# Slot tables built from BF16 one-hots, each value split into two small whole numbers

## The chip, the cores and the metric

The kernel runs on 1 core of one Trainium2 chip. The metric is the device time of one execution in microseconds (us), the median of several runs; less is better.

## The reference, cut to what matters

A graph of 6250 nodes with 256 channels goes through four blocks: graph attention, a mixture of 8 experts of which each node takes its 2 best (top-k), a graph convolution with gates, and a second layer of 8 experts of which each node takes its best one (argmax). For the change only the routing of the two expert layers matters:

```python
top_vals, top_idx = jax.lax.top_k(logits, K)          # K = 2, first expert layer
assign = jnp.argmax(probs, axis=-1)                   # second expert layer
```

The kernel doesn't run every expert on every node. It gives each choice (a node and an expert) a slot, sorted by expert into tiles of 128 slots, and runs each tile through its one expert.

## The kernel before, in words

The program is a sequence of stages, each an `nc.Block()` in which the engines get their own streams; at the end of a block all engines meet. For each of the two expert layers four blocks follow one another: routing, `slots` (L1714 and after), which works out for each choice the slot it goes to; `slot_tables` (L1625), which turns that list around; and the tiles (`mixture_tiles`, `routed_tiles`), which fetch the rows of each tile through the table.

`slot_tables` is what the change touches. Input are one or two lists `slot_of` (two for the mixture, one for the routed layer) that give each of 49 blocks of 128 nodes (NX = 49) the slot of each node. Output are `node_at` and `back_at`, [128, tiles] in whole numbers: for slot s = 128 * h + l the node that sits there is at partition l, column h. The mixture has T1 = 106 tiles, the routed layer T2 = 56. The turning around is done by products of one-hots on TensorE: for each pair of a block b and a list k (98 pairs for the mixture, 49 for the routed layer) VectorE writes `low_hot` [128 nodes, 128], which has the node's number plus one (`value`) at the column of the slot's low 7 bits (L1684), and `high_hot` [128 nodes, tiles], which has a 1 at the column of the slot's high bits (L1686). TensorE adds up the product of the two over all pairs in one PSUM bank `table` (L1669). All of it is FP32. Four pairs of buffers go round (DEEP = 4): VectorE waits on `hot_used` before it writes a buffer again, TensorE on `hot_ready` for both one-hots of its pair.

Ahead of the loop VectorE splits the slots in low and high part (L1676 to L1679, four operations for each list), and GpSimd writes `value` and `aside` with iota (L1660, L1662). Behind the loop VectorE copies the table from PSUM to `found` (L1689) and makes the two outputs with nine more small operations (L1690 to L1700). These operations ahead of and behind the loop are chained: `link` makes VectorE wait for each before the next. The queue of SP issues loads in the same block (L1655): the 16 expert weights of the mixture, for instance, which the tile stage needs.

The next block starts when all engines are through. Its first work is GpSimd's indirect fetch of rows through `node_at` (L1851 for the mixture, L2642 for the routed layer), after which TensorE begins with its first transposes.

Of the kernel before, what the change touches and what calls it, by code (L numbers as in the profile page):

```python
# [20 lines left out]
BF16 = mybir.dt.bfloat16  # L21
I32 = mybir.dt.int32
I16 = mybir.dt.int16
ALU = mybir.AluOpType
# [3 lines left out]
P = 128  # L28
# [5 lines left out]
NB = 50  # L34
# [67 lines left out]
def chained(engine, sem, start=0):  # L102

    count = [start]

    def link(instruction):
        count[0] += 1
        instruction.then_inc(sem, 1)
        engine.wait_ge(sem, count[0])

    return link
# [1513 lines left out]
def slot_tables(nc, st, name, slot_of, tiles, node_at, back_at, iota_free, loads, loaded):  # L1625

    DEEP = 4
    with ExitStack() as ctx:  # L1630
        def sb(what, shape, dt=F32):
            return ctx.enter_context(nc.sbuf_tensor(f"{name}_{what}", shape, dt))

        picks = len(slot_of)
        value = sb("value", [P, picks, NB])
        aside = sb("aside", [P, tiles])
        part = sb("part", [P, NB], I32)
        low, high = sb("low", [P, picks, NB]), sb("high", [P, picks, NB])
        low_hot = sb("low_hot", [P, DEEP, P])
        high_hot = sb("high_hot", [P, DEEP, tiles])  # L1640
        found = sb("found", [P, tiles])
        used = sb("used", [P, tiles])
        second = sb("second", [P, tiles])
        moved = sb("moved", [P, tiles])
        table = ctx.enter_context(nc.psum_tensor(f"{name}_table", [P, 512], F32))
        made = st.sem(f"{name}_made")
        chain = st.sem(f"{name}_chain")
        hot_ready = st.sem(f"{name}_hot_ready")
        hot_used = st.sem(f"{name}_hot_used")
        pairs = [(b, k) for b in range(NX) for k in range(picks)]  # L1650
        with nc.Block() as block:
            @block.sync
            def _(sp):
                for to, of in loads:
                    sp.dma_start(to, of, allow_slow_non_contiguous=True).then_inc(loaded, 16)  # L1655

            @block.gpsimd
            def _(pool):
                for k in range(picks):
                    nc.gpsimd.iota(value[:, k, :], pattern=[[P, NB]], base=1 + k * NB * P, channel_multiplier=1,  # L1660
                                   allow_small_or_imprecise_dtypes=True).then_inc(made, 1)
                nc.gpsimd.iota(aside[:], pattern=[[P, tiles]], base=picks * NB * P, channel_multiplier=1,  # L1662
                               allow_small_or_imprecise_dtypes=True).then_inc(made, 1)

            @block.tensor
            def _(pe):
                for n in range(len(pairs)):
                    pe.wait_ge(hot_ready, 2 * n + 2)
                    nc.tensor.matmul(table[:, 0:tiles], low_hot[:, n % DEEP, :], high_hot[:, n % DEEP, :],  # L1669
                                     start=(n == 0), stop=(n == len(pairs) - 1)).then_inc(hot_used, 1)  # L1670

            @block.vector
            def _(dve):
                link = chained(dve, chain)
                for k, slot in enumerate(slot_of):
                    link(nc.vector.tensor_scalar(part[:], slot[:], P - 1, None, ALU.bitwise_and))  # L1676
                    link(nc.vector.tensor_copy(low[:, k, :], part[:]))
                    link(nc.vector.tensor_scalar(part[:], slot[:], 7, None, ALU.arith_shift_right))
                    link(nc.vector.tensor_copy(high[:, k, :], part[:]))  # L1679
                dve.wait_ge(made, picks + 1)  # L1680
                for n, (b, k) in enumerate(pairs):
                    if n >= DEEP:
                        dve.wait_ge(hot_used, n - DEEP + 1)
                    nc.vector.tensor_scalar(low_hot[:, n % DEEP, :], iota_free[:], low[:, k, b:b + 1], value[:, k, b:b + 1],  # L1684
                                            ALU.is_equal, ALU.mult).then_inc(hot_ready, 1)
                    nc.vector.tensor_scalar(high_hot[:, n % DEEP, :], iota_free[:, 0:tiles], high[:, k, b:b + 1], None,  # L1686
                                            ALU.is_equal).then_inc(hot_ready, 1)
                dve.wait_ge(hot_used, len(pairs))
                link(nc.vector.tensor_copy(found[:], table[:, 0:tiles]))  # L1689
                link(nc.vector.tensor_scalar(used[:], found[:], 0.0, None, ALU.is_gt))  # L1690
                link(nc.vector.scalar_tensor_tensor(out=moved[:], in0=found[:], scalar=-1.0, in1=aside[:],
                                                    op0=ALU.add, op1=ALU.subtract))
                link(nc.vector.tensor_tensor(moved[:], moved[:], used[:], ALU.mult))
                link(nc.vector.tensor_tensor(moved[:], moved[:], aside[:], ALU.add))
                link(nc.vector.tensor_copy(back_at[:], moved[:]))
                link(nc.vector.tensor_scalar(second[:], found[:], float(NB * P), None, ALU.is_gt))
                link(nc.vector.scalar_tensor_tensor(out=second[:], in0=second[:], scalar=-float(NB * P), in1=found[:],
                                                    op0=ALU.mult, op1=ALU.add))
                link(nc.vector.tensor_scalar(second[:], second[:], -1.0, 0.0, ALU.add, ALU.max))
                link(nc.vector.tensor_copy(node_at[:], second[:]))  # L1700
# [1098 lines left out]
def build(nc, a, out):  # L2799
# [72 lines left out]
    with ExitStack() as ctx:  # L2872
# [3 lines left out]
        with ExitStack() as ffn:  # L2876
            scatter, gather = ([sb(ffn, f"{kind}{k}", [P, NB], I32) for k in range(2)] for kind in ("scatter", "gather"))
            expert_of = sb(ffn, "expert_of", [1, T1], I32)
            node_at, back_at = sb(ffn, "node_at", [P, T1], I32), sb(ffn, "back_at", [P, T1], I32)
            gamma, beta = sb(ffn, "gamma", [P, DC]), sb(ffn, "beta", [P, DC])  # L2880
            w1, b1, w2, b2 = (a[f"L0_ffn_{n}"] for n in ("W1", "b1", "W2", "b2"))
            width = w1.shape[2]
            weights = (sb(ffn, "mixture_w1", [P, EX, DC, width]), sb(ffn, "mixture_w2", [P, EX, width // P, D]),
                       sb(ffn, "mixture_b1", [P, width // P, EX]), sb(ffn, "mixture_b2", [P, EX, D]))
            loads = [(weights[0][:, e, :, :], w1[e].rearrange("(c p) h -> p c h", p=P)) for e in range(EX)]
            loads += [(weights[1][:, e, :, :], w2[e].rearrange("(c p) d -> p c d", p=P)) for e in range(EX)]
            loads += [(weights[3][:].rearrange("p e n -> p (e n)"),
                       b2.rearrange("e n -> (e n)").unsqueeze(0).to_broadcast([P, EX * D]))]
            loads += [(weights[2][:, c, :], b1[:, c * P:(c + 1) * P].rearrange("e p -> p e")) for c in range(width // P)]
            loaded = st.sem("mixture_weights_loaded")  # L2890
            loads += [(to[:], of.rearrange("(c p) -> p c", p=P)) for to, of in ((gamma, a["L0_ffn_gamma"]), (beta, a["L0_ffn_beta"]))]
            slots(nc, st, "mixture_slots", pick, scatter, gather, expert_of, ones, iota_part, before, T1)
            slot_tables(nc, st, "mixture_tables", scatter, T1, node_at, back_at, iota_free, loads, loaded)
            mixture_tiles(nc, st, rows_dram[0], y_dram, expert_of, node_at, back_at, weights, loaded, gamma, beta, ident)
# [4 lines left out]
        with ExitStack() as edges:  # L2899
# [26 lines left out]
        stores = [(bd_sb[:].rearrange("p e n -> p (e n)"), bd.rearrange("e n -> (e n)").unsqueeze(0).to_broadcast([P, EX * D])),  # L2926
                  (share_dram.rearrange("(p b) a -> p (b a)", p=P), routed_share[:, 0:NX])]
        slot_tables(nc, st, "routed_tables", [slot], T2, node_at, back_at, iota_free, stores, moved)
        routed_tiles(nc, st, rows_dram[1], share_dram, out, expert_of, node_at, back_at, w1_sb, b1_sb, wd_sb, bd_sb, fetched,
                     moved, ident, xn)  # L2930
# [18 lines left out]
```

## Time and profile before

| what | us |
|---|---|
| median of 3 runs | 5583.39 |
| lowest and highest run | 5578.36 and 5587.77 |
| the profiled execution's own time | 5573.82 |
| span of the profiled execution | 5571.7 |

The span is what the trace covers, from the first to the last instruction; the 2.1 us beside it lie around the program. The profiled execution was 9.6 us faster than the median of the runs, so differences are worked out within it and then added to the median. Of the span VectorE (DVE) was busy 70%, TensorE (PE) 66%, GpSimd (POOL) 47%, ScalarE (ACT) 36%. Such shares are an average over very different stages; the two blocks of `slot_tables` are about 48 us and 26 us of the whole.

### The profile page before, as it was taken

To read this page: it belongs to the slowest core of one execution; us is meant where nothing else is said; L and a number is where in the kernel's file an instruction comes from. 1 tells how busy PE (TensorE), PEld (TensorE's weight loads), DVE (VectorE), ACT (ScalarE), POOL (GpSimd) and SP (SyncE) were. 2 spreads that over 40 slices of the span, in tenths; PEclk is the share of its full clock that TensorE was granted. 3 is DMA by queue.
4 is the path that set the end of the run, shared out by engine and by line. 5 is a ranking of instruction groups with operands and counts; after the bars stand their busy time and mean duration, and the time that the engine had idled before them with its cause. 6 is when DMAs were issued, how large, how long until landed. Compare 5 with 4: busy or idle time off the path is not lost. (4 is left out here: it accounts for less than half of the span.)

```text
span 5571.7 us, 68116 instructions
## 1 busy us (share of the span) xinstructions
PE 3672.6 (66%) x15970; PEld 2711.9 (49%) x15971; DVE 3876.5 (70%) x5862; ACT 2006.2 (36%) x7777; POOL 2634.9 (47%) x2633
## 2 busy tenths in 40 slices
PE   4455057366666666666666656277995655897998
PEld 2233056244444444444444444166995655334887
DVE  6988689588888888888888866586334799603111
ACT  1111000355555555555555534152552100231332
POOL 0000348777777777777777755522663300001332
PEclk9777555688888888888888866588997577898999
DMA  3000301688888888888888897453224100500111
GB/s 105 34 35 35 115 26 45 221 241 241 241 241 240 241 241 241 241 241 241 241 242 240 238 176 175 147 163 98 71 70 141 52 0 0 161 0 29 48 51 32
DMA packets 366121, 785.96 MB, mean 141 GB/s; under 512 B 66083, under 2 KB 211537, under 8 KB 365518
## 3 DMA queue, kind: packets, MB, share of 16 engines
q0 software_dynamic: 187264, 597.05, 38.9%
q1 hardware_dynamic: 178774, 187.93, 9.9%
q8 instruction: 36, 0.59, 0.0%
q14 instruction: 47, 0.39, 0.0%
HBM read 639.63 MB, written 146.06 MB: 141 GB/s over the span
## 5 line engine op out<-in xcount | busy, mean ns | idle before, releaser
L1040 POOL DMA_INDIRECT at_kv<-kv_table,at_index x1920 | 1814.4, 945 | 672.6 <-issue 545.6
L1073 PE MATMUL at_sums<-at_weighted,ident 128*128 128x264 f32 x3840 | 1337.8, 507 | 877.8 <-DVE at_weighted L1181 877.8
L1073 PEld LDWEIGHTS at_sums<-at_weighted,ident 128*128 128x128 f32 x3840 | 891.9, 243 | 1293.4 <-DVE at_weighted L1181 1081.5
L1125 ACT ACTIVATE at_state<-at_state,at_fade 128x33 f32<-128x33 f32 x3840 | 870.6, 310 | 141.7 <-DVE at_state L1191 141.7
L1162 DVE TENSOR_TENSOR at_product<-at_kv,at_query 128x1024 f32<-128x1024 f32 x480 | 585.8, 1220 | 306.2 <-DMA at_kv<-kv_table,at_index 302.0
L1169 DVE TENSOR_REDUCE at_score<-at_product 128x32 f32<-128x1056 f32 x480 | 601.4, 1253 | 49.4
L1181 DVE TENSOR_TENSOR at_weighted<-at_kv,at_power 128x1056 f32<-128x1056 f32 x480 | 598.1, 1246 | 0.1
L1064 PE MATMUL at_query<-q_all,ident 128*128 x960 | 360.6, 465 | 88.8 <-PEq L893 76.8
L1116 ACT ACTIVATE at_power<-at_gap 128x32 f32<-128x32 f32 x480 | 96.5, 201 | 871.6 <-DVE at_gap L1175 871.6
L1751 POOL IOTA routed_slots_node<- 128x50 f32 x1 | 0.2, 173 | 666.3 <-ACTq L1748 666.3
L1064 PEld LDWEIGHTS at_query<-q_all,ident 128*128 128x128 f32 x960 | 240.7, 251 | 152.0 <-issue 89.7
L2313 PE MATMUL neighbours_table<-neighbours_heavy,neighbours_low 125*128 125x150 bf16 x1650 | 180.1, 298 | 141.1 <-DVE neighbours_heavy L2350 141.1
L2705 PE MATMUL rt_ph<-rt_xt,routed_w 128*128 128x256 f32 x896 | 230.2, 385 | 29.3 <-ACT xn L2729 28.3
L524 POOL IOTA row_no<- 128x50 f32 x1 | 0.2, 185 | 523.9 <-ACTq L521 523.9
L2313 PEld LDWEIGHTS neighbours_table<-neighbours_heavy,neighbours_low 125*128 125x128 bf16 x1650 | 174.7, 133 | 146.6 <-issue 146.6
L418 DVE TENSOR_TENSOR so_keys<-so_keys 128x1024 f32<-128x1024 f32 x171 | 209.5, 1225 | 26.5 <-ACT so_keys L487 21.2
L2695 PE MATMUL rt_py<-routed_wd,xn 128*128 x896 | 220.8, 379 | 0.0
L1926 DVE TENSOR_TENSOR mx_y<-mx_py,mixture_b 128x256 f32<-128x256 f32 x106 | 45.0, 424 | 247.3 <-PE mx_py L1971 247.3
L1960 PEld LDWEIGHTS mx_ph<-mx_xt,mx_w_at 128*128 128x128 f32 x1696 | 207.9, 194 | 5.9 <-issue 0.2
L1960 PE MATMUL mx_ph<-mx_xt,mx_w_at 128*128 128x128 f32 x1696 | 208.8, 277 | 0.0
L419 DVE TENSOR_TENSOR so_keys<-so_keys 128x1024 f32<-128x1024 f32 x171 | 208.2, 1218 | 0.0
L1191 DVE TENSOR_TENSOR at_state<-at_state,at_sums 128x264 f32<-128x264 f32 x480 | 202.3, 421 | 4.9 <-ACT at_state L1125 4.9
(580 smaller groups left out, 6211.8 us busy)
## 6 DMA issues: line engine op xcount, KB each, us to landing
part_states<-at_state SPq DMA_DIRECT2D x480, 136.0 KB, 3.5
at_kv<-kv_table,at_index POOLq DMA_INDIRECT x1920, 4.0
kv_table<-qkv_kv SPq DMA_DIRECT2D x50, 260.0 KB, 2.1
xn<-mixture_y SPq DMA_DIRECT2D x12, 896.0 KB, 8.9
mixture_w<-in_L_ffn_W SPq DMA_DIRECT2D x16, 512.0 KB, 8.7
routed_wd<-in_L_ffn_Wd SPq DMA_DIRECT2D x8, 1024.0 KB, 11.8
extra_states<-at_empty SPq DMA_DIRECT2D x1, 6800.0 KB, 36.7
jr_more<-extra_states SPq DMA_DIRECT2D x7, 952.0 KB, 6.7
```

The costliest lines, as they stand in the source:

```text
L418: nc.vector.tensor_tensor(to[:, :, 0, :], *pair, ALU.min).then_inc(exchanged, 1)
L1040: nc.gpsimd.indirect_dma_start(kv[:, u, j, :], None, kv_dram, bass.IndirectOffsetOnAxis(ap=index[:, u, j:j + 1], axis=0)).then_inc(gathere ...
L1064: nc.tensor.matmul(query[:, u % 2, 0:D], ident[:], q_all[:, bass.ds(block_no, 1), :].rearrange("p a d -> p (a d)"), start=True, stop=True) ...
L1073: last = nc.tensor.matmul(to, ident[:], weighted[:, u % RING, j, :], start=(j == 0), stop=(j == QUAD - 1))
L1125: last = nc.scalar.activation(state[:, u % SLOTS, at], state[:, (u - 1) % SLOTS, at], ACT.Copy, scale=fade[:, u % RING, h:h + 1])
L1162: nc.vector.tensor_tensor(product[:, :, :, 0:HD], kv[:, u % RING, :, 0:D].rearrange("p j (h d) -> p j h d", h=HEADS), query[:, v, 0:D].uns ...
L1169: nc.vector.tensor_reduce(score[:, v, 0:QUAD, :].rearrange("p j h -> p (j h)"), product[:].rearrange("p j h d -> p (j h) d"), AX.X, ALU.ad ...
L1181: nc.vector.tensor_tensor(weighted[:, u % RING, :, :].rearrange("p j (h d) -> p j h d", h=HEADS), kv[:, u % RING, :, KW:KVW].rearrange("p ...
L1960: last = nc.tensor.matmul(ph[:, k, hc // 2, hc % 2 * P:(hc % 2 + 1) * P], w1_at[:, k, c, hc * P:(hc + 1) * P], xt[:, k, c * P:(c + 1) * P] ...
L2313: last = nc.tensor.matmul(table[:, 0:WIDE], low[:, u, t, :], heavy[:, u, t, :, :].rearrange("p v n -> p (v n)"), start=False, stop=False)
L2695: last = nc.tensor.matmul(py[:, u % 2, k, 0:D], hidden[:, hc, k * P:(k + 1) * P], wd_sb[:, bass.ds(experts[k], 1), hc, :].rearrange("p a d ...
L2705: last = nc.tensor.matmul(ph[:, hc % PH, 0:2 * P], w1_sb[:, c, hc * P:(hc + 1) * P], xt[:, u % 2, c, :], start=(c == 0), stop=(c == DC - 1))
```

## The change

Each value is written as value_high * 128 + value_low, both whole numbers under 128, which BF16 holds exactly. `low_hot` is now a plain one-hot in BF16 without a value. `high_hot` holds two tables side by side, [128, 2, tiles] in BF16: one with `value_low` at the column of the high bits, one with `value_high`. One BF16 matmul of 2 * tiles columns takes the place of the FP32 matmul of `tiles` columns, and VectorE puts the two halves of the table together in FP32. The numbers 0 to 127 that the one-hots are compared with are kept in BF16 (`numbers`).

```diff
--- before.py
+++ after.py
@@ -1633,11 +1633,14 @@
 
         picks = len(slot_of)
         value = sb("value", [P, picks, NB])
+        split = sb("split", [P, NB], I32)
+        value_low, value_high = sb("value_low", [P, picks, NB]), sb("value_high", [P, picks, NB])
+        numbers = sb("numbers", [P, P], BF16)
         aside = sb("aside", [P, tiles])
         part = sb("part", [P, NB], I32)
         low, high = sb("low", [P, picks, NB]), sb("high", [P, picks, NB])
-        low_hot = sb("low_hot", [P, DEEP, P])
-        high_hot = sb("high_hot", [P, DEEP, tiles])
+        low_hot = sb("low_hot", [P, DEEP, P], BF16)
+        high_hot = sb("high_hot", [P, DEEP, 2, tiles], BF16)
         found = sb("found", [P, tiles])
         used = sb("used", [P, tiles])
         second = sb("second", [P, tiles])
@@ -1665,8 +1668,9 @@
             @block.tensor
             def _(pe):
                 for n in range(len(pairs)):
-                    pe.wait_ge(hot_ready, 2 * n + 2)
-                    nc.tensor.matmul(table[:, 0:tiles], low_hot[:, n % DEEP, :], high_hot[:, n % DEEP, :],
+                    pe.wait_ge(hot_ready, 3 * n + 3)
+                    nc.tensor.matmul(table[:, 0:2 * tiles], low_hot[:, n % DEEP, :],
+                                     high_hot[:, n % DEEP, :, :].rearrange("p v n -> p (v n)"),
                                      start=(n == 0), stop=(n == len(pairs) - 1)).then_inc(hot_used, 1)
 
             @block.vector
@@ -1677,16 +1681,26 @@
                     link(nc.vector.tensor_copy(low[:, k, :], part[:]))
                     link(nc.vector.tensor_scalar(part[:], slot[:], 7, None, ALU.arith_shift_right))
                     link(nc.vector.tensor_copy(high[:, k, :], part[:]))
+                link(nc.vector.tensor_copy(numbers[:], iota_free[:]))
                 dve.wait_ge(made, picks + 1)
+                for k in range(picks):
+                    link(nc.vector.tensor_copy(split[:], value[:, k, :]))
+                    link(nc.vector.tensor_scalar(split[:], split[:], P - 1, None, ALU.bitwise_and))
+                    link(nc.vector.tensor_copy(value_low[:, k, :], split[:]))
+                    link(nc.vector.tensor_tensor(value_high[:, k, :], value[:, k, :], value_low[:, k, :], ALU.subtract))
+                    link(nc.vector.tensor_scalar(value_high[:, k, :], value_high[:, k, :], 1.0 / P, None, ALU.mult))
                 for n, (b, k) in enumerate(pairs):
                     if n >= DEEP:
                         dve.wait_ge(hot_used, n - DEEP + 1)
-                    nc.vector.tensor_scalar(low_hot[:, n % DEEP, :], iota_free[:], low[:, k, b:b + 1], value[:, k, b:b + 1],
-                                            ALU.is_equal, ALU.mult).then_inc(hot_ready, 1)
-                    nc.vector.tensor_scalar(high_hot[:, n % DEEP, :], iota_free[:, 0:tiles], high[:, k, b:b + 1], None,
+                    nc.vector.tensor_scalar(low_hot[:, n % DEEP, :], numbers[:], low[:, k, b:b + 1], None,
                                             ALU.is_equal).then_inc(hot_ready, 1)
+                    for v, of in enumerate((value_low, value_high)):
+                        nc.vector.tensor_scalar(high_hot[:, n % DEEP, v, :], numbers[:, 0:tiles], high[:, k, b:b + 1], of[:, k, b:b + 1],
+                                                ALU.is_equal, ALU.mult).then_inc(hot_ready, 1)
                 dve.wait_ge(hot_used, len(pairs))
-                link(nc.vector.tensor_copy(found[:], table[:, 0:tiles]))
+                link(nc.vector.tensor_copy(used[:], table[:, 0:tiles]))
+                link(nc.vector.scalar_tensor_tensor(out=found[:], in0=table[:, tiles:2 * tiles], scalar=float(P), in1=used[:],
+                                                    op0=ALU.mult, op1=ALU.add))
                 link(nc.vector.tensor_scalar(used[:], found[:], 0.0, None, ALU.is_gt))
                 link(nc.vector.scalar_tensor_tensor(out=moved[:], in0=found[:], scalar=-1.0, in1=aside[:],
                                                     op0=ALU.add, op1=ALU.subtract))
```

## Rows read from the trace of the kernel before

**Rows 1.** The page: the span.

```profile
span 5571.7 us, 68116 instructions
```

**Rows 2.** Windows: us; PE, PEld, DVE, ACT, POOL busy; PE clock, DMA share, GB/s.

```profile
3796.90:3845.60 48.70, 43.26 (x196) 31.01 (x196) 47.35 (x214) 0.00 (x0) 0.49 (x3) 0.91 0.62 195
...
3827.00:3830.00 3.00, 3.00 (x15) 1.99 (x15) 3.00 (x15) 0.00 (x0) 0.00 (x0) 1.00 0.49 4
```

**Rows 3.** Groups of instructions, 3775 to 3860 us: busy us, mean ns | idle before.

```profile
L1669 PE MATMUL mixture_tables_table<-mixture_tables_high_hot,mixture_tables_low_hot 128*128 128x106 f32 x196 | 43.3, 331 | 16.6 <-DVE mixture_tables_high_hot L1686 16.6
L1684 DVE TENSOR_SCALAR mixture_tables_low_hot<-iota_free,mixture_tables_low,mixture_tables_value 128x128 f32<-128x128 f32 x98 | 32.5, 332 | 0.0
...
L1686 DVE TENSOR_SCALAR mixture_tables_high_hot<-iota_free,mixture_tables_high 128x106 f32<-128x106 f32 x98 | 25.5, 261 | 0.0
```

**Rows 4.** Timeline of VectorE at both ends of the mixture's loop, then GpSimd.

```profile
3798.96 0.34 DVE L1684 TENSOR_SCALAR mixture_tables_low_hot<-iota_free,mixture_tables_low,mixture_tables_value 128x128 f32<-128x128 f32 x1
...
3841.77 0.33 DVE L1684 TENSOR_SCALAR mixture_tables_low_hot<-iota_free,mixture_tables_low,mixture_tables_value 128x128 f32<-128x128 f32 x1
3842.02 0.26 DVE L1686 TENSOR_SCALAR mixture_tables_high_hot<-iota_free,mixture_tables_high 128x106 f32<-128x106 f32 x1
3842.85 0.27 DVE L1689 COPY mixture_tables_found<-mixture_tables_table 128x106 f32<-128x106 f32 x1 [0.56 <-PE mixture_tables_table L1669]
3843.15 0.22 DVE L1690 TENSOR_SCALAR mixture_tables_used<-mixture_tables_found 128x106 f32<-128x106 f32 x1
...
3846.75 0.96 POOL L1851 DMA_INDIRECT mx_rows<-mixture_rows,node_at  x1 [49.21 <-SPq L1845]
```

**Rows 5.** Timeline of VectorE at both ends of the routed layer's loop.

```profile
5090.24 0.35 DVE L1684 TENSOR_SCALAR routed_tables_low_hot<-iota_free,routed_tables_low,routed_tables_value 128x128 f32<-128x128 f32 x1
...
5110.30 0.35 DVE L1684 TENSOR_SCALAR routed_tables_low_hot<-iota_free,routed_tables_low,routed_tables_value 128x128 f32<-128x128 f32 x1
5110.56 0.25 DVE L1686 TENSOR_SCALAR routed_tables_high_hot<-iota_free,routed_tables_high 128x56 f32<-128x56 f32 x1
5112.00 0.22 DVE L1689 COPY routed_tables_found<-routed_tables_table 128x56 f32<-128x56 f32 x1 [1.20 <-PE routed_tables_table L1669]
```

**Rows 6.** Timeline: 63 TENSOR_SCALARs in a row with one pointer, first start and total.

```profile
942.47 12.97 DVE L952 TENSOR_SCALAR edge_masks<-iota_free,part_sorted_size 128x128 bf16<-128x128 f32 x63
```

**Rows 7.** Groups of VectorE elsewhere in the program: count | busy us, mean ns.

```profile
L2569 DVE TENSOR_SCALAR xn<-x,mean,rstd 128x256 f32<-128x256 f32 x49 | 16.1, 404 | 0.1
L940 DVE TENSOR_TENSOR el_low_hot<-el_numbers,el_col_low 128x3328 bf16<-128x3328 bf16 x62 | 117.3, 1891 | 7.6 <-PE el_table L923 6.4
L1162 DVE TENSOR_TENSOR at_product<-at_kv,at_query 128x1024 f32<-128x1024 f32 x480 | 585.8, 1220 | 306.2 <-DMA at_kv<-kv_table,at_index 302.0
L1782 DVE TENSOR_SCALAR mixture_slots_count<-mixture_slots_upto 128x8 f32<-128x8 f32 x1 | 0.2, 171 | 0.0
```

**Rows 8.** Timeline of single chained operations of VectorE: start us, us.

```profile
678.93 0.22 DVE L712 CAST pa_ones_half<-ones 128x128 bf16<-128x128 f32 x1
679.19 0.29 DVE L713 TENSOR_TENSOR pa_less_half<-before,ones 128x128 bf16<-128x128 f32 x1
...
3791.36 0.21 DVE L1799 TENSOR_TENSOR mixture_slots_slot<-mixture_slots_slot,mixture_slots_moved 128x50 f32<-128x50 f32 x1
3791.61 0.19 DVE L1800 CAST scatter<-mixture_slots_slot 128x50 int32<-128x50 f32 x1
```

**Rows 9.** Groups of TensorE with BF16 operands, and a weight load.

```profile
L2313 PE MATMUL neighbours_table<-neighbours_heavy,neighbours_low 125*128 125x150 bf16 x1650 | 180.1, 298 | 141.1 <-DVE neighbours_heavy L2350 141.1
...
L2313 PEld LDWEIGHTS neighbours_table<-neighbours_heavy,neighbours_low 125*128 125x128 bf16 x1650 | 174.7, 133 | 146.6 <-issue 146.6
```

**Rows 10.** Windows around the starts of the two tile stages, columns as in rows 2.

```profile
5100.00:5112.00 12.00, 11.96 (x57) 11.79 (x56) 10.80 (x52) 0.00 (x0) 0.00 (x0) 0.50 0.00 1
...
3855.00:3856.00 1.00, 1.00 (x7) 1.00 (x7) 0.69 (x1) 0.90 (x4) 0.00 (x0) 0.50 0.21 70
...
3857.00:3858.00 1.00, 1.00 (x10) 0.97 (x9) 0.00 (x0) 0.73 (x4) 0.00 (x0) 1.00 0.00 0
```

## The prediction

> **What bounds the kernel now.** I read the page first: the span is 5571.7 us [rows 1]. Averages over it say little here, since the change touches two short blocks only, so I went on to the windows of these blocks. In the mixture's block (48.7 us) VectorE is busy 47.35 us and TensorE 43.26 us, GpSimd and ScalarE hardly at all [rows 2]. Two engines that are both nearly full: which one sets the pace has to be read from waits. The groups of instructions answer it: ahead of the 98 `low_hot` and the 98 `high_hot` VectorE was idle for 0.0 us, so it never stood in the wait for a free buffer [rows 3]. The timeline says the same: the pairs follow one another from the first start at 3798.96 to the last at 3841.77 us, that is 42.81 / 97 = 0.441 us for each [rows 4], of which `low_hot` takes 0.25 us from start to start and `high_hot` the other 0.19. TensorE keeps up with that, in FP32 with two passes for each product (196 records for 98 pairs) [rows 3]; only its last product is waited for, 0.56 us [rows 4]. In the routed layer's block a pair takes (5110.30 - 5090.24) / 48 = 0.418 us, 0.26 for `low_hot` and 0.16 for `high_hot`; here TensorE lies a little behind at the end, and VectorE waits 1.20 us for it [rows 5]. **So VectorE's instructions set the length of both blocks**, and nothing hides it: the loads of the expert weights in the same block are through by 3827 us (4 GB/s from there on) [rows 2], 18 us before the tables are, and GpSimd's first fetch of the next block comes 1.1 us after the end of this one at 3845.6, its wait put down to the block's end [rows 2, 4].
>
> **What the change costs on that path, part by part.**
>
> *The operations in the loop.* Removed for each pair: one `low_hot` with two pointers (`low` and `value` are read per partition) and one `high_hot` with one pointer. Added: one `low_hot` with one pointer, and two `high_hot` with two pointers, all BF16 in and out. No row shows a TENSOR_SCALAR from BF16 to BF16, so I bound each.
> First the price of a column in FP32, for the same form with two pointers: 404 ns at 256 columns and 332 at 128 make 0.56 ns a column [rows 3, 7], so 0.072 us for 128 columns, 0.059 for 106, 0.031 for 56. Then the start-to-start time with one pointer at 128 columns: 63 in 12.97 us, less some 0.1 for the last one's end, make 0.205 us [rows 6]; without columns 0.133. With two pointers it is 0.255 (between 0.25 and 0.26) [rows 4, 5]; without columns 0.183. A second pointer thus costs 0.05 us, however many columns there are.
> - Upper bound, BF16 no faster than FP32: `low_hot` 0.205, each `high_hot` 0.255 less the missing columns, 0.243 for 106 and 0.215 for 56. A pair takes 0.691 us in the mixture and 0.635 in the routed layer.
> - Lower bound, columns cost nothing: 0.133 + 2 * 0.183 = 0.499 us in both.
> - Taken: a column at half the price. The nearest row for that is another operation: TENSOR_TENSOR at 1024 FP32 columns takes 1220 ns, at 3328 BF16 columns 1891 ns [rows 7], so 1.19 against 0.57 ns a column, starts included. That gives 0.169 + 2 * 0.213 = 0.595 us and 0.169 + 2 * 0.199 = 0.567 us.
>
> Against 0.441 and 0.418 that is 0.154 us more for each of 98 pairs and 0.149 us more for each of 49: 15.1 + 7.3 = **22.4 us**. By the upper bound it is 24.5 + 10.6 = 35.1 us, by the lower 5.7 + 4.0 = 9.7 us. The third instruction costs more than narrower columns give, because most of each instruction's time isn't columns.
> The Trainium skill ("VectorE: DVE Perf Modes", section "The perf-mode tier table") has `tensor_scalar` at four BF16 elements a cycle in place of two of FP32; with that page's 0.96 GHz an estimate by it is 33 ns for 128 columns, and the loops' sum would again be some 22 us. The same page ("Rules for kernel authors") says to minimize the count of operations, which speaks against this change; the 0.133 us without columns agrees.
>
> *TensorE in the loop.* One BF16 product of 212 or 112 columns takes the place of two FP32 passes. The nearest BF16 product has 150 columns, 298 ns, with a weight load of 133 ns beside it [rows 9]; scaled up to 212 columns that is 0.42 us at most, under 0.499, so TensorE doesn't set the pace at either bound. What it saves is not on the path, save the wait for its last product: 0.56 us in the mixture stays about that, 1.20 in the routed layer falls to some 0.55, **-0.65 us**.
>
> *The waits.* VectorE's wait on `hot_used` stays one for each pair, and TensorE, faster than before, releases earlier. TensorE's wait is for three instructions now; behind it only the next product is queued. No DMA is moved and no queue of SP or GpSimd is passed; SP's loads in these blocks wait for nothing.
>
> *Ahead of the loop.* `numbers` is one cast of 128 columns in each block; such a cast is followed by the next after 0.26 us [rows 8], 0.52 us for both. Splitting `value` takes five chained operations on 50 columns for each of three lists, from start to start 0.25 us for the TENSOR_TENSOR and some 0.225 for the others [rows 8], 1.15 us for a list, **3.45 us** in all. GpSimd works 0.49 us in the whole block [rows 2], beside VectorE's splitting of the slots, so `value` is there and the wait on `made` costs nothing.
>
> *Behind the loop.* The copy of the table stays, and one SCALAR_TENSOR_TENSOR comes in: as much as the copy, 0.30 us for 106 columns from start to start [rows 4], and by its 0.22 us about 0.25 for 56 [rows 5]. **0.55 us.** VectorE works alone there.
>
> *The stages behind.* Both tile stages begin later by the sum and are otherwise the same. TensorE does less work in the loops, so its granted clock could be lower behind them; but the routed loop already has 0.50 of full speed, and the mixture's tiles, too, run at 0.50 up to 3856 us and at 1.00 from 3857 on [rows 10], that is, 1.2 and then 2.4 GHz. There is no lead to lose but a microsecond or two by where the clock rises; I take 0 and keep 2 us either way.
>
> Sum: 22.4 - 0.65 + 0.52 + 3.45 + 0.55 = **26.3 us** slower; bounds 13.6 and 39.0. Against the profiled execution's 5573.82 us that is 5600.1. That execution was 9.6 us under the median of the runs, 5583.39, and the forecast is given against the median: **5609.7 us**, 0.47% slower.
>
> **The rivals.**
> - *BF16 brings nothing to VectorE's columns.* For it: no row shows the form. Against it: TENSOR_TENSOR halves its columns' price [rows 7]. Then the upper bound holds, +39.0 us, 5622.
> - *Columns nearly free.* Then +13.6 us, 5597. For it: at the halved price the columns are 0.016 to 0.036 us of instructions of some 0.2 us, so little is left to go. Against it: no row has a column for less than that price.
> - *Faster: an instruction's fixed part falls.* It decides in the loop on VectorE. Before, the loops take 98 * 0.441 + 49 * 0.418 = 63.7 us; less the 3.9 us around them, 59.8 us is left for 147 pairs, 0.407 us a pair, or 0.136 us an instruction. Below that the change wins. For it: the smallest TENSOR_SCALAR without pointers, 8 columns wide, takes 171 ns [rows 7], of which some 0.07 overlaps with the next start (0.26 long, 0.19 apart [rows 4]), so about 0.10 us apart; if pointers and columns both cost nothing in BF16, a pair takes 0.30 us, and the sum is 147 * 0.30 - 63.7 + 3.9 = -15.7 us, 5568. Against it: the pointers stay FP32, and a pointer costs the same 0.05 us at 106 and 128 columns. The Trainium skill ("VectorE: DVE Perf Modes", section on the TRN2 errata) gives 58 cycles and the columns by the mode's factor as an instruction's time: by it three BF16 instructions would take an estimated 0.27 us, on this rival's side. The trace speaks against it: by that formula an FP32 one of 128 columns would take 0.127 us, and it takes 0.205 [rows 6].
> - *No change that can be measured: the tables are hidden, or TensorE had set the pace after all.* Then 5583. Against it: 0.0 us of idle time on VectorE in the loop [rows 3], and no load that outlasts the block [rows 2].
>
> **How the numbers follow.** A measurement of this kernel can tell some 0.2%, 11 us, from no change. My case with the halved columns has a chance of 0.69; BF16 for nothing 0.15; columns nearly free 0.06 and still slower by over 11 us, though near it, so that I put a third of it with the next; no change 0.07; faster 0.03. Hence slower 0.88, within 0.2% 0.09, faster 0.03. The range goes from the lower bound less a few us of the runs' own spread (5578 to 5588) to the upper bound: 5594 to 5625. Left out are the cases of no change and of a gain, and a little at both ends.
>
> **What the profile would show.** The loops' VectorE groups idle 0.0 still, with three starts a pair: `low_hot` 0.17, each `high_hot` 0.21 apart; the mixture's block about 18 us longer, the routed one 8 us. TensorE with 98 and 49 products in place of 196 and 98, idle between them. The prediction is wrong if VectorE's pair takes under 0.41 us, if it waits on `hot_used`, or if the tile stages change by more than 2 us.

## The result, and the profile after

| | us |
|---|---|
| before, median of 6 runs | 5583.26 |
| changed, median of 6 runs (lowest to highest) | 5610.0 (5608.46 to 5612.08) |
| ratio, 95% interval | 1.0049 [1.0037, 1.0061] |

The change costs 26.7 us, half a per cent. The profiled executions alone would tell another number: their spans are 5571.7 and 5610.0 us, 38.3 us apart. Where that difference lies is read from TensorE's timeline: the first product of `slots`, just ahead of each of the two changed blocks, and the first transpose of the tiles behind it. First the kernel before, then the changed one:

```profile
3779.90 1.70 PE L1760 MATMUL mixture_slots_ps<-mixture_slots_both,ones 128*128 128x400 f32 x2 [13.47 <-DVE mixture_slots_both L1772]
...
3849.62 0.66 PE L1950 MATMUL mx_px<-ident,mx_rows 128*128 128x128 f32 x2 [6.81 <-DMA mx_rows<-mixture_rows,node_at]
...
5075.20 1.04 PE L1760 MATMUL routed_slots_ps<-routed_slots_both,ones 128*128 128x400 f32 x1 [8.22 <-DVE routed_slots_both L1774]
...
5120.51 0.88 PE L2686 MATMUL rt_px<-ident,xn 128*128 128x128 f32 x3 [8.54 <-DMA xn<-routed_rows,routed_node_at]
```

```profile
3791.07 1.70 PE L1774 MATMUL mixture_slots_ps<-mixture_slots_both,ones 128*128 128x400 f32 x2 [13.19 <-DVE mixture_slots_both L1786]
...
3878.82 0.66 PE L1964 MATMUL mx_px<-ident,mx_rows 128*128 128x128 f32 x2 [7.05 <-DMA mx_rows<-mixture_rows,node_at]
...
5104.20 1.04 PE L1774 MATMUL routed_slots_ps<-routed_slots_both,ones 128*128 128x400 f32 x1 [8.22 <-DVE routed_slots_both L1788]
...
5157.97 1.09 PE L2700 MATMUL rt_px<-ident,xn 128*128 128x128 f32 x4 [8.93 <-DMA xn<-routed_rows,routed_node_at]
```

The changed execution comes 11.2 us late to the first of these, ahead of anything that was changed; that much the two executions differ by themselves. The mixture's stretch grew from 69.7 to 87.8 us, by 18.0, and the routed layer's from 45.3 to 53.8, by 8.5. Together 26.5 us: the whole of the difference of the medians. From here on every kernel is read by these two stretches and by the time of a pair in the loop.

The groups of the changed kernel (mixture first, then the routed layer), to be set beside [rows 3]:

```profile
L1672 PE MATMUL mixture_tables_table<-mixture_tables_high_hot,mixture_tables_low_hot 128*128 128x212 bf16 x98 | 35.2, 359 | 42.4 <-DVE mixture_tables_high_hot L1698 42.4
L1698 DVE TENSOR_SCALAR mixture_tables_high_hot<-mixture_tables_numbers,mixture_tables_high,mixture_tables_value_low 128x106 bf16<-128x106 bf16 x98 | 29.2, 298 | 0.0
L1698 DVE TENSOR_SCALAR mixture_tables_high_hot<-mixture_tables_numbers,mixture_tables_high,ixture_tables_value_high 128x106 bf16<-128x106 bf16 x98 | 29.1, 297 | 0.0
L1695 DVE TENSOR_SCALAR mixture_tables_low_hot<-mixture_tables_numbers,mixture_tables_low 128x128 bf16<-128x128 bf16 x98 | 23.3, 238 | 0.0
...
L1672 PE MATMUL routed_tables_table<-routed_tables_high_hot,routed_tables_low_hot 128*128 128x112 bf16 x49 | 13.5, 275 | 28.3 <-DVE routed_tables_high_hot L1698 28.3
```

VectorE still never waits, now with three groups in place of two; TensorE waits for VectorE's last one-hot, in each pair. One instruction of VectorE became shorter (238 ns for `low_hot` in place of 332), the others not: 297 ns for 106 BF16 columns with two pointers against 261 for 106 FP32 columns with one. VectorE's timeline, ahead of the mixture's loop, at both ends of it, and behind it, answers to [rows 4]:

```profile
3810.13 0.23 DVE L1684 CAST mixture_tables_numbers<-iota_free 128x128 bf16<-128x128 f32 x1
...
3812.46 0.19 DVE L1691 TENSOR_SCALAR ixture_tables_value_high<-ixture_tables_value_high 128x50 f32<-128x50 f32 x1
3812.68 0.25 DVE L1695 TENSOR_SCALAR mixture_tables_low_hot<-mixture_tables_numbers,mixture_tables_low 128x128 bf16<-128x128 bf16 x1
...
3870.68 0.24 DVE L1695 TENSOR_SCALAR mixture_tables_low_hot<-mixture_tables_numbers,mixture_tables_low 128x128 bf16<-128x128 bf16 x1
...
3870.84 0.30 DVE L1698 TENSOR_SCALAR mixture_tables_high_hot<-mixture_tables_numbers,mixture_tables_high,mixture_tables_value_low 128x106 bf16<-128x106 bf16 x1
3871.06 0.30 DVE L1698 TENSOR_SCALAR mixture_tables_high_hot<-mixture_tables_numbers,mixture_tables_high,ixture_tables_value_high 128x106 bf16<-128x106 bf16 x1
...
3871.81 0.27 DVE L1701 COPY mixture_tables_used<-mixture_tables_table 128x106 f32<-128x106 f32 x1 [0.45 <-PE mixture_tables_table L1672]
3872.11 0.27 DVE L1702 SCALAR_TENSOR_TENSOR mixture_tables_found<-mixture_tables_table,mixture_tables_used 128x106 f32<-128x106 f32 x1
3872.41 0.22 DVE L1704 TENSOR_SCALAR mixture_tables_used<-mixture_tables_found 128x106 f32<-128x106 f32 x1
```

A pair takes (3870.68 - 3812.68) / 97 = 0.598 us, 0.16 from `low_hot` to the next start and 0.22 for each `high_hot`. Ahead of the loop stand 2.55 us that were not there, behind it 0.30. The same in the routed layer, beside [rows 5]:

```profile
5120.65 0.25 DVE L1695 TENSOR_SCALAR routed_tables_low_hot<-routed_tables_numbers,routed_tables_low 128x128 bf16<-128x128 bf16 x1
...
5148.06 0.23 DVE L1695 TENSOR_SCALAR routed_tables_low_hot<-routed_tables_numbers,routed_tables_low 128x128 bf16<-128x128 bf16 x1
...
5149.08 0.22 DVE L1701 COPY routed_tables_used<-routed_tables_table 128x56 f32<-128x56 f32 x1 [0.37 <-PE routed_tables_table L1672]
```

That is 27.41 / 48 = 0.571 us a pair, and the wait for TensorE's last product is 0.37 us, where it was 1.20.

The windows of the changed kernel over the loop's end and the start of the tiles, with columns as in [rows 2]:

```profile
3840.00:3870.00 30.00, 18.07 (x51) 5.22 (x50) 30.00 (x152) 0.00 (x0) 0.00 (x0) 0.50 0.00 1
...
3880.00:3885.00 5.00, 4.85 (x23) 4.78 (x24) 0.57 (x1) 3.40 (x9) 2.68 (x3) 0.50 0.37 105
3885.00:3886.00 1.00, 1.00 (x8) 1.00 (x8) 0.12 (x1) 0.33 (x2) 0.00 (x0) 0.68 0.03 8
3886.00:3887.00 1.00, 1.00 (x10) 1.00 (x10) 0.00 (x0) 0.71 (x3) 0.00 (x0) 1.00 0.00 0
```

TensorE, with its pauses between products, was granted 0.50 (1.2 GHz) in the loop. In the tiles the clock rises 7 us after their first transpose, as it did before [rows 10]; the mixture's tiles lost nothing.

### The profile page after: what moved, and what is told of

It is laid out like the page before. It is cut to its first block and busy times, and to the rows that moved or that the text cites. A ratio compares the mean times of both kernels' runs of the same rounds, so it can differ in the third digit from the quotient of the medians.

```text
span 5610.0 us, 67987 instructions
## 1 busy us (share of the span) xinstructions
PE 3663.1 (65%) x15822; PEld 2687.5 (48%) x15824; DVE 3904.8 (70%) x6028; ACT 2006.7 (36%) x7777; POOL 2636.4 (47%) x2633
```

## The experiments

The theory under test: VectorE's count of instructions, each with a fixed part that BF16 doesn't touch, sets the length of the loops; what TensorE saves is off the path. The times below stand against runs of the kernel before on the same chip. Their median was 5578.22 us for four of the experiments (FP32 `numbers`, the fourth instruction, the second pointer, and seven pairs in 4 instructions) and 5574.12 us for the other four; the differences to those are what is compared. The changed kernel was not run again beside them: its 26.7 us come from the table above.

**The width of a column.** `numbers` stays FP32.

```diff
-        numbers = sb("numbers", [P, P], BF16)
+        numbers = sb("numbers", [P, P])
```

> The changed kernel, but the numbers that the one-hots are compared with stay FP32; the one-hots that VectorE writes are BF16 as before, so only the width of what it reads changes. Theory (a column costs half as much with BF16 at both ends): a pair goes from 0.598 us to about 0.69 us in the mixture and from 0.573 to about 0.635 in the routed layer, 98 x 0.09 + 49 x 0.06 = 12 us more than the changed kernel, some 5622 us. Rival (columns cost nothing to speak of, or what counts is the width of what is written): no change, 5610 us, pairs as in the changed kernel.

Measured: 5617.48 us, 1.0069 [1.0053, 1.0084], 39.3 us more than the kernel before, so some 12.5 us more than the changed kernel's 26.7. The intervals of the two ratios overlap; the loop decides it. Its timeline, first and last pair of the mixture:

```profile
3809.08 0.29 DVE L1695 TENSOR_SCALAR mixture_tables_low_hot<-mixture_tables_numbers,mixture_tables_low 128x128 bf16<-128x128 f32 x1
...
3875.53 0.30 DVE L1695 TENSOR_SCALAR mixture_tables_low_hot<-mixture_tables_numbers,mixture_tables_low 128x128 bf16<-128x128 f32 x1
3875.73 0.35 DVE L1698 TENSOR_SCALAR mixture_tables_high_hot<-mixture_tables_numbers,mixture_tables_high,mixture_tables_value_low 128x106 bf16<-128x106 f32 x1
3875.97 0.35 DVE L1698 TENSOR_SCALAR mixture_tables_high_hot<-mixture_tables_numbers,mixture_tables_high,ixture_tables_value_high 128x106 bf16<-128x106 f32 x1
```

0.685 us a pair, and 0.633 in the routed layer (expected 0.69 and 0.635); the two stretches are 11.5 us longer than the changed kernel's. The 340 columns of a pair cost 0.087 us less with BF16 at both ends, 0.26 ns each, about half of the 0.56 ns that FP32 rows gave; FP32 on the reading side alone is enough to lose that. These pairs also stand where the prediction put its upper bound (0.691 and 0.635), which rests on [rows 6], a form that reads FP32 and writes BF16, too.

**One instruction more.** The high half is written once more, into a buffer that nothing reads.

```diff
+                    nc.vector.tensor_scalar(spare[:, n % DEEP, :], numbers[:, 0:tiles], high[:, k, b:b + 1], value_high[:, k, b:b + 1],
+                                            ALU.is_equal, ALU.mult).then_inc(hot_ready, 1)
```

> The changed kernel with a fourth instruction on VectorE for each pair: the high half of high_hot is written once more, into a spare buffer that nothing reads. Theory (VectorE's count of instructions sets the pace): each pair longer by one more such instruction, 0.217 us in the mixture and 0.205 in the routed layer, 21.3 + 10.0 = 31 us more, 5641 us. Rival (TensorE or the exchange between the engines sets the pace, and VectorE has time to spare): less than 5 us more, with idle time on VectorE falling instead.

Measured: 5637.13 us, 1.0105 [1.009, 1.0121], 58.9 us more than the kernel before, 32 more than the changed kernel. The timeline at the loop's two ends:

```profile
3807.63 0.25 DVE L1696 TENSOR_SCALAR mixture_tables_low_hot<-mixture_tables_numbers,mixture_tables_low 128x128 bf16<-128x128 bf16 x1
...
3886.81 0.25 DVE L1696 TENSOR_SCALAR mixture_tables_low_hot<-mixture_tables_numbers,mixture_tables_low 128x128 bf16<-128x128 bf16 x1
```

0.816 us a pair, 0.218 more than in the changed kernel; 0.775 in the routed layer, 0.204 more. The fourth instruction costs its full price in each pair: VectorE sets the pace and has nothing to spare. The rival falls.

**One pointer more.** `low_hot` is multiplied by a 1.0 that is read per partition.

```diff
-                    nc.vector.tensor_scalar(low_hot[:, n % DEEP, :], numbers[:], low[:, k, b:b + 1], None,
-                                            ALU.is_equal).then_inc(hot_ready, 1)
+                    nc.vector.tensor_scalar(low_hot[:, n % DEEP, :], numbers[:], low[:, k, b:b + 1], unit[:, 0:1],
+                                            ALU.is_equal, ALU.mult).then_inc(hot_ready, 1)
```

> The changed kernel, but low_hot is multiplied by a 1.0 that is read per partition: same count of instructions, one pointer more for each pair. Theory (a second pointer costs 0.05 us whatever the columns): pairs 0.65 and 0.625 us, 147 x 0.05 = 7.4 us more, 5617 us. Rival (the pointers' cost is hidden in BF16 or belongs to the FP32 form): pairs as in the changed kernel, 5610 us.

Measured: 5616.12 us, 1.0068 [1.0052, 1.0083], 37.9 us more than the kernel before, 11 more than the changed kernel, whose interval this one overlaps; its four runs reach from 5607.67 to 5617.24 us, so here, too, the loop decides. In the timeline the mixture's first and last `low_hot` are these:

```profile
3800.22 0.31 DVE L1697 TENSOR_SCALAR mixture_tables_low_hot<-mixture_tables_numbers,mixture_tables_low,mixture_tables_unit 128x128 bf16<-128x128 bf16 x1
...
3864.08 0.32 DVE L1697 TENSOR_SCALAR mixture_tables_low_hot<-mixture_tables_numbers,mixture_tables_low,mixture_tables_unit 128x128 bf16<-128x128 bf16 x1
```

0.658 us a pair, and (5144.51 - 5114.11) / 48 = 0.633 in the routed layer, both 0.06 more than without the pointer. A second pointer, together with the multiplication that reads it, costs 0.06 us in BF16, a little more than the 0.05 that the rows of the kernel before gave; the stretches grew by 9.3 us. What the pointer costs without the second operation was not tried.

**TensorE's work doubled, after and before.** In the changed kernel each BF16 product is issued twice, the second into a bank that nothing reads, and the buffers are released only behind the second; then the same in the kernel before, with its FP32 products. Each copy loads its weights again. The added product of the changed kernel:

```diff
+                    nc.tensor.matmul(again[:, 0:2 * tiles], low_hot[:, n % DEEP, :],
+                                     high_hot[:, n % DEEP, :, :].rearrange("p v n -> p (v n)"),
+                                     start=(n == 0), stop=(n == len(pairs) - 1)).then_inc(hot_used, 1)
```

> The changed kernel with each BF16 product issued twice, the second into a PSUM bank that nothing reads; VectorE's instructions are untouched. Theory (TensorE has time to spare in the changed loops and is on the path with its last product alone): pairs stay at 0.598 and 0.573 us, VectorE idle 0.0, the time within 2 us of the changed kernel's 5610 us. Rival (the exchange of products for buffers has a share in the pace): each pair longer by a good part of a product, 0.1 to 0.2 us, 15 to 30 us more.

Measured: 5600.67 us, 1.0046 [1.0031, 1.0062], 26.6 us more than the kernel before, as the changed kernel. VectorE's first operation of a pair and the added product in the mixture (ns min/median/max, first and last start):

```profile
L1699 DVE TENSOR_SCALAR mixture_tables_low_hot<-mixture_tables_numbers,mixture_tables_low x98: 235/245/254, 3808.0 to 3866.0; 128x128 bf16<-128x128 bf16 x98
L1676 PE MATMUL mixture_tables_again<-mixture_tables_high_hot,mixture_tables_low_hot x98: 382/383/386, 3808.9 to 3866.9; 128*128 128x212 bf16 x98
```

Pairs of (3866.0 - 3808.0) / 97 = 0.598 and, in the routed layer, 0.571 us, as in the changed kernel. A whole second product for each pair costs nothing, so TensorE has at least half of its time free there.

> The kernel before with each FP32 product issued twice, the second into a PSUM bank that nothing reads; VectorE's instructions are untouched. It shows how far TensorE was from setting the pace before the change. Theory (TensorE was nearly as full as VectorE, 0.44 us of work a pair in the mixture, so that its own saving by BF16 would have been worth nothing only because VectorE was just ahead): twice the work makes TensorE the pace, some 0.85 us a pair in both layers, 98 x 0.41 + 49 x 0.43 = 61 us more than the kernel before, and VectorE shows idle time on the released buffers. Rival (TensorE stretched its work to VectorE's pace and had half of its time free): less than 10 us more.

Measured: 5600.46 us, 1.0045 [1.003, 1.006], 26.3 us more than the kernel before, between the two expectations, and the two layers split: the mixture's stretch grew by 2.5 us, the routed layer's by 21.0. The windows of both loops, and VectorE's waits on released buffers in each (us in all, times, longest):

```profile
3813.00:3852.00 39.00, 39.00 (x351) 38.93 (x349) 37.89 (x170) 0.00 (x0) 0.00 (x0) 1.00 0.57 172
5098.00:5141.00 43.00, 41.90 (x196) 41.89 (x196) 24.95 (x101) 0.00 (x0) 0.00 (x0) 0.50 0.07 26
```

```profile
DVE mixture_tables_low_hot L1687 <- PE mixture_tables_table L1671: 0.9, 3, 0.3
```

```profile
DVE routed_tables_low_hot L1687 <- PE routed_tables_table L1671: 15.3, 44, 0.3
```

In the mixture, at a granted clock of 1.00 (2.4 GHz), twice the products go through at (3850.36 - 3805.89) / 97 = 0.458 us a pair, where one of each took 0.441: there the rival holds, and TensorE had about half of its time free before the change. In the routed layer, at 0.50 (1.2 GHz), a pair takes (5137.79 - 5098.54) / 48 = 0.818 us, so TensorE sets the pace, and one FP32 product of two passes takes it some 0.41 us, just what VectorE needed (0.418). There the theory holds.

What splits the layers is the clock. At the start of the mixture's loop it was still 0.50, and the products of 106 columns started 3807.88 - 3807.45 = 0.43 us apart there, hardly less than VectorE's 0.441; all three of VectorE's waits end by 3810.2 us, about when the clock rose. The window and two products:

```profile
3806.00:3809.00 3.00, 2.53 (x12) 2.53 (x13) 2.68 (x12) 0.00 (x0) 0.00 (x0) 0.50 1.03 401
...
3807.45 0.63 PE L1671 MATMUL mixture_tables_again<-mixture_tables_high_hot,mixture_tables_low_hot 128*128 128x106 f32 x2
3807.88 0.63 PE L1671 MATMUL mixture_tables_table<-mixture_tables_high_hot,mixture_tables_low_hot 128*128 128x106 f32 x2
```

**Two instructions in place of three.** One SCALAR_TENSOR_TENSOR writes both halves; the two values, in BF16, lie side by side in `halves`.

```diff
-                    for v, of in enumerate((value_low, value_high)):
-                        nc.vector.tensor_scalar(high_hot[:, n % DEEP, v, :], numbers[:, 0:tiles], high[:, k, b:b + 1], of[:, k, b:b + 1],
-                                                ALU.is_equal, ALU.mult).then_inc(hot_ready, 1)
+                    both = [P, 2, tiles]
+                    nc.vector.scalar_tensor_tensor(out=high_hot[:, n % DEEP, :, :], in0=numbers[:, 0:tiles].unsqueeze(1).to_broadcast(both),
+                                                   scalar=high[:, k, b:b + 1], in1=halves[:, k, b, :].unsqueeze(2).to_broadcast(both),
+                                                   op0=ALU.is_equal, op1=ALU.mult).then_inc(hot_ready, 1)
```

> The changed kernel, but both halves of high_hot come from one SCALAR_TENSOR_TENSOR over 2 x tiles columns (numbers compared with the high part, times the pair of values, broadcast): two instructions a pair in place of three, as many columns, two more small copies for each list ahead of the loop. Theory A (a fixed part is saved, and columns cost 1.04 ns as for FP32 TENSOR_TENSOR): pairs of 0.52 and 0.42 us, 13 us less than the changed kernel, still 13 us more than the kernel before. Theory B (columns at 0.52 ns as for BF16 TENSOR_TENSOR): pairs of 0.41 and 0.36 us, 27 us less than the changed kernel, equal to the kernel before. Rival (it is the columns and not the count of instructions that cost): no change or slower than the changed kernel.

Measured: 5585.97 us, 1.0022 [1.0013, 1.0032], 11.9 us more than the kernel before: theory A, which had 13. The instructions that read or write `high_hot`, one line for each layer (ns min/median/max, first and last start):

```profile
L1701 DVE SCALAR_TENSOR_TENSOR mixture_tables_high_hot<-mixture_tables_numbers,mixture_tables_high,mixture_tables_halves x98: 433/434/436, 3809.5 to 3859.2; 128x212 bf16<-128x212 bf16 x98
```

```profile
L1701 DVE SCALAR_TENSOR_TENSOR routed_tables_high_hot<-routed_tables_numbers,routed_tables_high,routed_tables_halves x49: 326/326/329, 5108.6 to 5128.2; 128x112 bf16<-128x112 bf16 x49
```

(434 - 326) / 100 = 1.08 ns a column: four times what columns cost in a TENSOR_SCALAR from BF16 to BF16 (the changed kernel's pairs differ by 0.027 us for 100 columns, 0.27 ns each), and still the one instruction is cheaper than the two (pairs of 0.512 and 0.410 us against 0.598 and 0.571). With 106 or 56 columns it is the count that weighs here.

**Seven pairs at once.** The same split, but 4 instructions write the one-hots of 7 pairs, against numbers and values that are broadcast; then 3, with one multiplication for both halves. In both, the seven pairs lie interleaved (G = 7 is the innermost dimension of the one-hots' buffers), the slots and values are BF16, and two sets of buffers go round in place of four. The instructions of the first of the two:

```diff
+                    wide = [P, tiles, G]
+                    nc.vector.tensor_tensor(plain[:, u], numbers[:, 0:tiles, :], high[:, k, of].unsqueeze(1).to_broadcast(wide),
+                                            ALU.is_equal).then_inc(plain_ready, 1)
+                    nc.vector.tensor_tensor(low_hot[:, u], numbers[:], low[:, k, of].unsqueeze(1).to_broadcast([P, P, G]),
+                                            ALU.is_equal).then_inc(hot_ready, 1)
...
+                    dve.wait_ge(plain_ready, n + 1)
+                    for v, by in enumerate((value_low, value_high)):
+                        nc.vector.tensor_tensor(high_hot[:, u, v], plain[:, u], by[:, k, of].unsqueeze(1).to_broadcast(wide),
+                                                ALU.mult).then_inc(hot_ready, 1)
```

> The same split and the same products in BF16, but VectorE writes the one-hots of 7 pairs with 4 instructions (TENSOR_TENSOR against broadcast numbers: low_hot, a plain high one-hot, and that times value_low and value_high) in place of 21. Theory (the fixed part of an instruction is what the change pays for): by 0.52 ns a column and some 0.14 us of fixed part, a batch of 7 takes about 2.2 us in the mixture and 1.65 us in the routed layer, a pair 0.31 and 0.23 us against 0.441 and 0.418 in the kernel before; with the split of value, the wider numbers and TensorE's last batch that is 98 x 0.13 + 49 x 0.18 - 7 = 14 us less than the kernel before, some 5569 us. Rival (columns cost more than that, or TensorE's weight loads with a stride of 7 elements set the pace): 0.4 us a pair or more, no gain over the kernel before, and VectorE waiting for the buffers.

Measured: 5568.06 us, 0.998 [0.9971, 0.9989], 10.2 us less than the kernel before, 4 short of the theory. A pair takes (3839.57 - 3808.30) / 13 / 7 = 0.344 us in the mixture and (5103.47 - 5094.07) / 6 / 7 = 0.224 in the routed layer. In the mixture a batch takes 2.41 us where 2.2 was expected, and VectorE waits 2.6 us for the last products. The timeline of that wait:

```profile
3841.68 0.13 PEld L1677 LDWEIGHTS mixture_tables_table<-mixture_tables_high_hot,mixture_tables_low_hot 128*128 128x128 bf16 x1 [0.17 <-issue]
3842.01 0.13 PEld L1677 LDWEIGHTS mixture_tables_table<-mixture_tables_high_hot,mixture_tables_low_hot 128*128 128x128 bf16 x1 [0.20 <-issue]
...
3843.87 0.27 DVE L1712 COPY mixture_tables_used<-mixture_tables_table 128x106 f32<-128x106 f32 x1 [2.60 <-PE mixture_tables_table L1677]
```

TensorE's weight loads come 0.33 us apart, 7 of them in 2.3 us: about as long as VectorE's batch. VectorE waits for a released buffer 6 times, 1.9 us in all, and TensorE's first load of a batch waits for VectorE, so the two engines share the pace there.

> The batched kernel with value_low and value_high multiplied in by one instruction over both halves: 3 instructions a batch in place of 4, the same columns. Theory (a fixed part of some 0.14 us is saved 21 times): 3 us less than the batched kernel, so some 13 us less than the kernel before. Rival (the wider broadcast costs its columns twice): 1484 and 784 columns at another 0.52 ns, 13 to 14 us more than the batched kernel, slower than the kernel before.

Measured: 5560.78 us, 0.9976 [0.9967, 0.9985], 13.3 us less than the kernel before. It beats both kernels. Against the batched one, the intervals overlap and the stretches are 0.4 us shorter in each layer, where 3 us in all were expected. The rival (dearer columns) falls; part of the saving went into waiting, as the mixture's waits show, first of the batched kernel, then of this one:

```profile
DVE mixture_tables_plain L1703 <- PE mixture_tables_table L1677: 1.9, 6, 0.5
```

```profile
DVE mixture_tables_plain L1703 <- PE mixture_tables_table L1677: 2.8, 11, 0.5
```

In the routed layer, where the profile shows no such wait of VectorE, the one instruction takes 0.53 us to the next start and the two took 0.60, so the fixed part of a TENSOR_TENSOR saved there is 0.07 us, not 0.14.

## Why the prediction held, and which of its steps did not

- *What bounds the loops.* That VectorE's instructions set the length was right: 0.0 us of idle time before and after, and a fourth instruction cost its full price. The step beside it failed: the prediction read TensorE's 43.26 us of 48.7 [rows 2] as nearly full, "Two engines that are both nearly full". With the FP32 products doubled the mixture's loop grew by 0.017 us a pair only; at a clock of 1.00 half of TensorE's time was free. The verdict on VectorE came from its idle time and not from TensorE's busy share, so the error cost nothing in the sum. In the routed layer, at 0.50, TensorE was really at the edge (0.41 us of 0.418).
- *The loops.* 22.4 us were forecast; measured 98 x 0.157 + 49 x 0.153 = 22.9 us. The halved column, taken from another operation's rows, held (0.598 and 0.571 us against 0.595 and 0.567), and the kernel with FP32 numbers stands at the upper bound. Inside, one size was off: a second pointer with its multiplication costs 0.06 us in place of 0.05. By the Trainium skill ("VectorE: DVE Perf Modes", section "The perf-mode tier table"), `tensor_scalar` handles four BF16 elements a cycle against two of FP32. The trace agrees: 0.26 ns a column less with BF16 `numbers` than with FP32 ones, about half of 0.56.
- *Ahead of and behind the loops.* 3.97 and 0.55 us forecast; measured 2.55 + 1.41 and 0.30 + 0.25.
- *TensorE's last product.* -0.65 us forecast; -0.83 in the routed layer, and -0.11 in the mixture, where none was expected: -0.94 in all.
- *The stages behind.* Taken as 0, with 2 us kept either way, right: in the mixture's tiles the clock rises 7 us after the first transpose in both kernels, and the stretches behind the two first transposes, up to the routed layer's `slots` and to the end, changed by -0.2 and +0.8 us.
- The sum of the measured terms is 26.5 us, as the two stretches show, beside 26.3 forecast and 26.7 between the medians. The errors of the loops (+0.5) and of the last product (-0.3) partly cancel, and that 5609.7 us met the median of 5610.0 so closely is luck too: the six runs of the kernel before alone spread over 9 us.
- *The rivals.* BF16 for nothing was run as such (FP32 `numbers`) and costs more than the change does. The instruction's fixed part did not fall in BF16: 0.16 us from start to start with one pointer and 128 columns is 0.13 without the columns, as in FP32 [rows 6]. The Trainium skill ("VectorE: DVE Perf Modes", section on the TRN2 errata) gives an instruction of VectorE from SBUF to SBUF 58 cycles beside its columns, by that page's 0.96 GHz an estimated 0.06 us, and itself measures some 150 cycles in place of the 58 for a single copy. The 58 cycles are not borne out here: 0.13 us with one pointer.

## What to carry to other kernels

Where one-hots are a hundred columns wide, an instruction of VectorE is mostly fixed part and pointers. Here the narrower columns gave back 0.02 to 0.03 us an instruction and a further instruction cost 0.20 to 0.22, so the narrower type could not pay for it; writing several one-hots with one instruction did pay. Judge a pace by who waits, not by who is busy: an engine that waits for nothing sets it, and an engine beside it that shows 90% busy can still have half of its time free, or nearly none at half the clock. To tell such a case, double the suspect's work.

## What the runs showed of the hardware

Not expected was how far TensorE's records stretch. One FP32 product's two passes show 331 ns each on average and fill the mixture's loop [rows 3], yet four passes fit into 0.458 us when they are issued, at the same granted clock of 1.00. At 0.50, in the routed layer, four passes of 56 columns need 0.818 us. And the doubled BF16 products, 0.36 and 0.38 us by the records, fit two into 0.598 us at 0.50.

The interleaved buffers of the batched kernels have a price on TensorE. Its products read weights and columns with a stride of 7 elements; those of the changed kernel, of the same shapes and type and also at 0.50, read them without gaps. First the changed kernel's products, then the batched kernel's, mixture and routed layer:

```profile
L1672 PE MATMUL mixture_tables_table<-mixture_tables_high_hot,mixture_tables_low_hot x98: 357/359/363, 3813.4 to 3871.4; 128*128 128x212 bf16 x98
...
L1672 PE MATMUL routed_tables_table<-routed_tables_high_hot,routed_tables_low_hot x49: 272/275/278, 5121.4 to 5148.8; 128*128 128x112 bf16 x49
```

```profile
L1677 PE MATMUL mixture_tables_table<-mixture_tables_high_hot,mixture_tables_low_hot x98: 505/509/522, 3810.1 to 3843.3; 128*128 128x212 bf16 x98
...
L1677 PE MATMUL routed_tables_table<-routed_tables_high_hot,routed_tables_low_hot x49: 353/358/369, 5095.4 to 5105.9; 128*128 128x112 bf16 x49
```

A column costs (359 - 275) / 100 = 0.84 ns without gaps and (509 - 358) / 100 = 1.51 ns with the stride. Two of the doubled products start 0.15 us apart (3830.23 and 3830.38 us), the strided ones 0.33. So the stride has a part in the pace that the batched mixture loop shares with TensorE; what the loop would gain from one-hots without gaps was not tried.
